# Float32 transposes of the probabilities, issued between the high-part and the low-part matmuls of the value stage

**Profiler page.** How to read it: one execution, slowest core, us unless ns; L and a number is a source line. 1 busy time by engine, 2 the same in 40 slices (tenths; PEclk the granted TensorE clock), 3 DMA queues, 4 the chain that set the end, 5 groups by cost and what they waited for, 6 DMA issues and landing times.

```text
span 2107.3 us, 40612 instructions
## 1 busy us (share of the span) xinstructions
PE 2077.0 (99%) x13521; PEld 1363.9 (65%) x13521; DVE 1195.5 (57%) x2358; ACT 828.0 (39%) x1270; POOL 131.6 (6%) x80
## 2 busy tenths in 40 slices
PE   7999999999999999999999999999999999998999
PEld 6566676667666676667666676667666676665666
DVE  7766655555555555555555555555545556666644
ACT  5433444344433444344433343344334343334322
POOL 1444200000000000000000000000000000011200
PEclk9999999999999999999999999999999999999999
DMA  6644202221222202221222202221222102222000
GB/s 209 236 163 171 108 24 100 80 80 45 80 80 80 84 21 100 80 80 45 80 80 81 83 21 98 80 80 45 80 80 89 71 26 94 80 80 81 11 10 21
DMA packets 37278, 170.21 MB, mean 81 GB/s; under 512 B 3444, under 2 KB 15750, under 8 KB 18822
## 3 DMA queue, kind: packets, MB, share of 16 engines
q1 hardware_dynamic: 37254, 169.90, 22.3%
HBM read 151.01 MB, written 18.87 MB: 81 GB/s over the span
## 4 chain that ended last, share of the span: by engine, by line
PE 97%; DVE 2%; issue 1%; ACT 0%; POOL 0%; DVEq 0%; POOLq 0%; ACTq 0%
PE psum L530 21%; PE psum L462 18%; PE psum L464 18%; PE psum L463 18%; PE psum L532 11%; PE psum L519 11%; DVE w_parts L816 0%; DVE pT_lo L1079 0%; PE psum L471 0%; DVE wo_lo L816 0%; DVE pT_hi L1077 0%; DVE w_parts L822 0%; DVE bias L923 0%; DVE vo L878 0%; DVE vT_lo L878 0%
## 5 line engine op out<-in xcount | busy, mean ns | idle before, releaser
L530 PE MATMUL psum<-vo,pT_hi 128*128 128x512 f16 x2048 | 692.9, 379 | 0.2
L703 ACT ACTIVATE pT_hi<-psum 128x512 f16<-128x512 f32 x512 | 301.7, 594 | 784.3 <-PE psum L519 783.9
L532 PE MATMUL psum<-vo,pT_lo 128*128 128x256 f16 x2048 | 558.2, 273 | 0.0
L900 DVE TENSOR_TENSOR pT_lo<-psum,pT_hi 128x512 f16<-128x512 f32 x512 | 352.6, 690 | 356.4 <-ACT pT_hi L703 356.3
L462 PE MATMUL psum<-k_mem,q_mem 128*128 128x512 f16 x1024 | 388.5, 379 | 0.0
L463 PE MATMUL psum<-k_mem,q_mem 128*128 128x512 f16 x1024 | 388.3, 379 | 0.0
L464 PE MATMUL psum<-k_mem,q_mem 128*128 128x512 f16 x1024 | 388.3, 379 | 0.0
L530 PEld LDWEIGHTS psum<-vo,pT_hi 128*128 128x128 f16 x2048 | 200.4, 98 | 183.9 <-DVE pT_lo L900 1.6
L519 PEld LDWEIGHTS psum<-ident,logits 128*128 128x128 f32 x2048 | 253.5, 141 | 93.9 <-DVE pT_lo L900 1.9
L519 PE MATMUL psum<-ident,logits 128*128 128x128 f32 x2048 | 305.9, 273 | 0.0
L697 ACT ACTIVATE logits<-logits,negmax 128x2048 f32<-128x2048 f32 x128 | 255.4, 1995 | 63.5 <-DVE negmax L895 63.5
(11 more groups left out here) (116 smaller groups left out, 1940.3 us busy)
## 6 DMA issues: line engine op xcount, KB each, us to landing
bias<-bias_tiles SPq DMA_DIRECT2D x112, 1024.0 KB, 4.8
adj_raw<-in_adj SPq DMA_DIRECT2D x16, 1024.0 KB, 6.8
bias_tiles<-bias SPq DMA_DIRECT2D x16, 1024.0 KB, 4.8
x_raw<-in_x SPq DMA_DIRECT2D x8, 256.0 KB, 2.7
rows<-in_x SPq DMA_DIRECT2D x2, 1024.0 KB, 8.6
logits<-in_L_ffn_w SPq DMA_DIRECT2D x8, 256.0 KB, 3.7
bias<-in_L_ffn_w SPq DMA_DIRECT2D x8, 256.0 KB, 6.5
logits<-in_L_gnn_Wk SPq DMA_DIRECT2D x3, 512.0 KB, 13.4
```

The costliest lines, as they stand in the source:

```text
L530: nc.tensor.matmul(bank(OUT0 + par), pT_hi[:, g, sl], vo[:, t].rearrange("p a d -> p (a d)"), start=(t == 0), stop=False)
L532: mm = nc.tensor.matmul(bank(OUT0 + par)[:, D:2 * D], pT_lo[:, g, sl], vo[:, t, 0], start=False, stop=(t == NT - 1))
L703: nc.scalar.activation(pT_hi[:, g], pT_bank(g, last_tile), ACT.Copy).then_inc(pT_hi_ready, 1)
L900: nc.vector.tensor_tensor(pT_lo[:, g], pT_bank(g, last_tile), pT_hi[:, g], ALU.subtract).then_inc(pT_split, 1)
```

**Starting point.**

| what | value |
|---|---|
| time, median of 3 runs | 2109.63 us |
| lowest and highest run | 2107.92, 2109.93 us |
| span of the profiled execution | 2107.3 us |
| TensorE matmul busy | 2077.0 us (99%) |
| TensorE weight load busy | 1363.9 us (65%) |
| VectorE busy | 1195.5 us (57%) |
| ScalarE busy | 828.0 us (39%) |
| chain of waits on TensorE | 97% |
| of it: transposes, line 519 | 11% |
| granted TensorE clock from 900 to 911 us | 1.00 |

**Reference program.**

```python
a = jnp.einsum('hnd,hmd->hnm', q, k) * scale
a = a + spatial_encoding + edge_encoding      # both are adj
a = jnp.where(mask, -1000000.0, a)            # mask: adj == 0
a = jax.nn.softmax(a, axis=-1)
a = jnp.where(mask, 0.0, a)
out = jnp.einsum('hnm,hmd->hnd', a, v)
out = out.transpose(1, 0, 2).reshape(n, h * d)
return out @ Wout
```

**Modification.** In the loop over tile pairs the four transposes of a group are no longer issued together ahead of the value stage's eight matmuls. Transpose b comes between the high-part and the low-part matmul of block b. The number of matmuls, transposes and weight loads stays, and so do their operands. The same wait for a free PSUM bank now stands ahead of the first transpose, which is behind the first high-part matmul. The wait for the probabilities stays ahead of the group's value stage. The last two tiles of a head keep the old order. The score function gets an optional callback as well, which nothing uses; the order of its matmuls is the same.

```diff
+            def probs_block(g, par, group, b):
+
+                if b == 0:
+                    pe.wait_ge(pT_split, group + 1)
+                mm = nc.tensor.transpose(pT_bank(g, False)[:, b * P:(b + 1) * P],
+                                         logits[:, par, g * BANK + b * P:g * BANK + (b + 1) * P], ident[:])
+                if b == 3:
+                    mm.then_inc(pT_ready, 1)
...
-            def weigh(g, par, group):
+            def weigh(g, par, group, between=None):
...
                     nc.tensor.matmul(bank(OUT0 + par), pT_hi[:, g, sl], vo[:, t].rearrange("p a d -> p (a d)"),
                                      start=(t == 0), stop=False)
+                    if between is not None:
+                        between(b)
                     mm = nc.tensor.matmul(bank(OUT0 + par)[:, D:2 * D], pT_lo[:, g, sl], vo[:, t, 0],
                                           start=False, stop=(t == NT - 1))
...
                             group = g4 + 4 * i + (4 * k2 + g - 8)
-                            if g < 2:
-                                transpose_probs(g + 2, k2, group + 2)
-                            else:
-                                if g == 2:
-                                    pe.wait_ge(probs_ready, ub + i + k2)
-                                transpose_probs(g - 2, 1 - k2, group + 2)
+                            to, par = (g + 2, k2) if g < 2 else (g - 2, 1 - k2)
+                            if g == 2:
+                                pe.wait_ge(probs_ready, ub + i + k2)
                             if g == 0:
                                 pe.wait_ge(rows_added, ub + i + (k2 - 1))
-                            weigh(g, k2, group)
+                            weigh(g, k2, group, lambda b: probs_block(to, par, group + 2, b))
```

More of the change, by code:

```diff
@@ L500, in project, with scores @@
                 mm.then_inc(proj_ready, 1)
-            def scores(g, unit2, s):
+            def scores(g, unit2, s, between=None):
                 if g % 2 == 0:
@@ L506, in scores @@
                 q = bass.ds(s * P, P) if not isinstance(s, int) else slice(s * P, (s + 1) * P)
+                ms = slice(g * BANK, (g + 1) * BANK)
+                n = 0
                 for k in range(DC):
-                    mm = three(bank(g), qT_hi[:, k, q], qT_lo[:, k, q],
-                               kT_hi[:, k, g * BANK:(g + 1) * BANK], kT_lo[:, k, g * BANK:(g + 1) * BANK],
-                               k == 0, k == DC - 1)
+                    for a, b in ((qT_hi, kT_hi), (qT_hi, kT_lo), (qT_lo, kT_hi)):
+                        mm = nc.tensor.matmul(bank(g), a[:, k, q], b[:, k, ms], start=(n == 0), stop=(n == 5))
+                        if between is not None:
+                            between(n)
+                        n += 1
                 if g % 2 == 1:
                     mm.then_inc(scores_ready, 1)
+            def probs_block(g, par, group, b):
[5 more added lines that the diff above has]
+                    mm.then_inc(pT_ready, 1)
             def transpose_probs(g, par, group, last_tile=False):
```

**Outcome.** The kernel needs nearly the same time, 0.28% more.

The changed kernel takes 2115.37 us (median; 2113.17 to 2115.73) where the kernel before takes 2109.33 us in the same comparison: ratio 1.0028, with a 95% interval of 1.0018 to 1.0037, so 6 us slower, 0.3% and clear of noise.

A forecast was written before the change was run, and what follows sets the result against it. TensorE was taken to bound the kernel, busy for 99% of the span. Per group, 6 x 0.215 + 4 x (0.215 + 0.109 + 0.11) = 3.03 us, as before, so 2110 us was forecast, range 2099 to 2120.

The forecast's parts named there:

- No transpose takes less of TensorE in its new place: Attention loop: each transpose still takes about 0.11 us between float16 matmuls, so a group stays at 3.03 us.
- The strongest way to slower is a price for changing between float32 and float16, 11 us at 4 ns: Attention loop, 448 groups: eight float32/float16 changes per group instead of two, 11 us more, 2120 us; slower had chance 0.18.
- The transposes end 1.2 us later, over 2 us of slack stay, and no wait is born: Attention groups: the low part is wanted two groups on, so transposes ending about 1.2 us later make TensorE wait nowhere.
- no difference: Whole kernel: the time stays the same as before, 2110 us forecast, chance 0.68.
- the upper end: Whole kernel: 2120 us, reached if each change between float32 and float16 costs 4 ns, 11 us in all.

**Why the prediction was right in the loop and missed the end of the head.**

**The main cause.** The changed kernel is 6.0 us slower (2109.33 to 2115.37 us) because the transposes of the last group of the loop end 1.2 us later. From each group of transposes ScalarE makes a float16 high part and VectorE then the low part, and the value matmuls two groups on need both. The low part of that last group starts 0.65 us later on VectorE, with all that is queued behind it there, and the next low part that TensorE wants comes late: TensorE stands for 0.85 us per head instead of 0.2 us in six heads, and for 0.69 and 0.51 us instead of nothing in the first and the last. That sums to 6 x 0.65 + 0.69 + 0.51 = 5.1 us over the attention stage; the other 0.8 us come behind it and are told under what stays open. With only the last group of each tile pair put back to the old order the kernel takes 2109.59 us, no different from before; with only that group interleaved it takes 2115.13 us.

**"No transpose takes less of TensorE in its new place": right.** The prediction read this off neighbours that the old trace already had: a transpose followed by a float16 load took 0.11 us like those followed by a float32 load, and a transpose behind a 512-column matmul left that one at its usual 0.22 us. After the change a high-part matmul, the transpose behind it and the low-part matmul take 0.22, 0.11 and 0.11 us, a group is 3.03 us, and the loop of a head is 167.82 us in both traces. The float32 weight load of 141 ns, 43 ns more than a float16 one, was never what the transposes waited for. The Trainium skill, page "TensorE: Matmul & The Clock Gate", section "Weight-path perf modes — Fast Weight Load (FWL) and DoubleRow", has a fast path for loads of 128 columns that are not float32; the two load durations, 98 and 141 ns, agree with that, and the matmul times show that nothing hangs on it here.

**"The strongest way to slower is a price for changing between float32 and float16, 11 us at 4 ns": fell.** It named a loss of the right sign from a mechanism that isn't there. Six more borders in each of some 55 groups leave the loop at 167.82 us to the last digit shown, so a border costs less than a tenth of a nanosecond. With seven groups of eight interleaved the kernel took 2109.59 us.

**"The transposes end 1.2 us later, over 2 us of slack stay, and no wait is born": this step failed.** The shift was sized well (1.2 us measured) and in the loop the slack is there: the low part now ends at 909.97 us and is wanted at 912.82. But slack was counted there alone, with 3.03 us per group. Behind the loop there are no score matmuls, a group is 1.74 us, and two groups on come 2.6 us sooner. TensorE already waited there before the change, for about 0.2 us in six heads; the page's row for the weight loads of the high-part matmuls showed it, with 1.6 us of waiting for the low part, and the prediction did not use it. The prediction also took the low part's own delay for the whole delay. The operation that TensorE waits for belongs to another group, whose transposes stand behind the loop; it is late since it comes after the delayed one on VectorE. It could have started near 960.5 us, when its high part was there, and started at 961.01, when the next head's normalisation statistics ahead of it were done. With these statistics moved before the loop in six heads it starts as soon as its high part is there, TensorE's wait in these heads is about 0.36 us, and the kernel takes 2112.02 us. The Trainium skill, page "PSUM — Partial Sum Buffer", section "Engine vs sequencer instructions", calls the queues of VectorE and ScalarE strict FIFO; this trace agrees, with 0.5 us lost by an operation whose data were ready.

**The size.** 2110 us was forecast as the likeliest and "no difference" as the likeliest kind; 2115.4 us is inside the range of 2099 to 2120 us, but for another reason than the one that the upper end was drawn for: nothing in the working bounded the wait that came, so that the range held is luck.

**What stays open.** From the last high-part matmul to the end of the span the profiled executions take 0.8 us more after the change (190.4 against 189.6 us). With the last group of each tile pair put back it is 189.7 us again, with that group alone interleaved 190.6. The rows that VectorE finishes there are not later: TensorE goes on behind the last normalisation 5.0 us after that matmul in both. From there to the last matmul of the expert gate the granted clock is 0.69 on average before and 0.52 after, TensorE is busy for 2.18 us instead of 1.75, and the stretch is 0.4 us longer. Then ScalarE waits 2.30 us instead of 1.98 for the first expert weights from memory, which is another 0.3 us. Why the clock fell sooner and why that transfer landed later was not tried.

**What to carry to other kernels.**

Before moving an operation into a "free" place, look for its neighbours in the old trace: each pair of instructions that the new order makes may already be there, with its price. Then follow what the move delays into the prologue and the epilogue of the loop, where the work that hid the delay is missing, and along the whole queue of the engine that waits. A wait of 0.2 us at such a place means that its slack is already gone.

**What was not expected of the hardware.**

A float32 transpose of 128 columns takes 0.109 us of TensorE from start to start, the same as a 256-column float16 matmul (0.11 us), whether a float32 load (141 ns) or a float16 load (98 ns) comes behind it and whether it stands among its like or between float16 matmuls.
